# Moving the small row transfers, the gate transfers and the normalisation to other engines, with q and k held in blocks of two tiles

## What was changed

- The four small DMAs from `nmT` to `QT` are issued by ScalarE, one in each of slots 4 to 7 of a tile, where SyncE issued all four in slot 4.
- The store of the gates and their eight loads are issued by SyncE, where ScalarE issued them.
- q and k rows of a whole batch form one ring entry (ring of two), where a pair of tiles did (ring of three). A stored part is one DMA of three parts, where it was three DMAs of six. Loads are then 18 DMAs for a batch, where they were 12. The operand that is held in TensorE is read at a stride of eight elements, where it was four.
- The normalisation goes from two GpSimd operations a batch to four ScalarE activations; the sum of the experts' two halves and the silu product go from GpSimd to VectorE, and one ScalarE copy is dropped.
- The result of layer 0 is written over `x_all`; a new buffer `xk` takes the place that `x_all` had in layer 1.

```diff
+            def load_rows(n, kind):
+                if n >= RING:
+                    sp.wait_ge(ex_psum, NU * RTL * (n - RING + 1))
+                sp.wait_ge(rows_stored[kind], 16 * (n + 1))
+                m, base = (QT, KT)[kind % 2], HALF * (kind // 2)
+                for at, a, b in (((0, 0, 3), (3, 0, 2), (5, 0, 1)), ((0, 0, 3), (3, 1, 3), (5, 2, 3)))[kind % 2]:
+                    r0, r1 = base + HD * at, base + HD * (at + b - a)
+                    of = qk_dram[n % 2, kind, a:b].rearrange("n (d j) s -> (n d) j s", d=HD)
+                    if kind in (0, 3):
+                        for w in range(RTL // WT):
+                            sp.dma_start(woven(m, r0, r1, n, w), of[:, :, WX * w:WX * w + WX]).then_inc(rows_loaded[kind][n % RING], 16)
+                    else:
+                        sp.dma_start(ring(m, r0, r1, n), of).then_inc(rows_loaded[kind][n % RING], 16)
...
-                t = TPB * k + l // NU - 1
-                if l % NU == 4 and 0 <= t < TILES:
-                    sp.wait_ge(ms_emptied, filled("nm", t))
-                    for h in range(NH):
-                        x0 = P * (t % 2) + BLK * h
-                        sp.dma_start(plain(QT, NMROW, AROW, t // 2 % RING)[:, :, x0:x0 + BLK],
-                                     nmT[12 * h:12 * h + 12, :]).then_inc(nm_rows, 16)
                 if 0 <= k + 1 < B:
...
+                    for kind, stored, loaded in ((0, 29, 33), (2, 35, 38), (1, 41, 43), (3, 46, 49)):
+                        if l == stored:
+                            store_rows(k + 1, kind)
+                        if l == loaded:
+                            load_rows(k + 1, kind)
                     if l == 49:
-                        bottom_keys(2 * k + 2)
...
+                        sp.wait_ge(ms_emptied, filled("gT", k + 1))
+                        sp.dma_start(gate_dram[(k + 1) % 2], gT[(k + 1) % 2][0:NE0, :]).then_inc(gate_stored, 16)
+                    if l in (52, 54, 57):
+                        gates_in(k + 1, (52, 54, 57).index(l))
                 if 0 <= k < B:
+                    if l in (10, 18, 22, 30, 35):
+                        gates_in(k, 3 + (10, 18, 22, 30, 35).index(l))
...
@@ ScalarE
+                if 4 <= l % NU < 4 + NH and 0 <= t < TILES:
+                    h = l % NU - 4
+                    if h == 0:
+                        act.wait_ge(ms_emptied, filled("nm", t))
+                    x0 = P * (t % RTL) + BLK * h
+                    act.dma_start(ring(QT, NMROW, AROW, t // RTL)[:, :, x0:x0 + BLK],
+                                  nmT[12 * h:12 * h + 12, :]).then_inc(nm_rows, 16)
...
-                if nxt and l == 49:
-                    act.wait_ge(ms_emptied, filled("gT", k + 1))
-                    act.dma_start(gate_dram[(k + 1) % 2], gT[(k + 1) % 2][0:NE0, :]).then_inc(gate_stored, 16)
-                if nxt and l in (52, 54, 57):
-                    gates_in(k + 1, (52, 54, 57).index(l))
-                if now and l in (10, 18, 22, 30, 35):
-                    gates_in(k, 3 + (10, 18, 22, 30, 35).index(l))
+                if 0 <= k + 2 < B and l in (56, 57, 58, 60):
+                    normalize(k + 2, (56, 57, 58, 60).index(l))
```

More of the change, by code:

```diff
@@ L31 @@
 AROW = NMROW + 3
-RING = 3
-PAIR = 2 * P
+RING = 2
+RTL = 4
+RTX = RTL * P
+WT = 2
+WX = WT * P
 WIN = 64
@@ L41 @@
 V_AT = (9, 10, 12, 13)
+BY_HEAD, BY_TOKEN = "p (q x s) -> p q x s", "p (q s x) -> p q x s"
 LN_EPS = 1e-5
@@ L70, in sem @@
             return ctx.enter_context(nc.semaphore(name))
-        x_all = sb("x_all", [P, TILES, D + 1])
-        x1_all = sb("x1_all", [P, TILES, D])
+        x_all = sb("x_all", [P, TILES, D])
         ident = sb("ident", [P, P])
@@ L127, in build @@
         nt = sb("nt", [P, TILES])
+        nmr = sb("nmr", [P, TILES])
         xn = sb("xn", [P, TPB, D])
@@ L133, in build @@
         parts2 = sb("parts2", [P, 2, 3, S], BF16)
-        QT = sb("QT", [P, RING, NJ * PAIR], BF16)
-        KT = sb("KT", [P, RING, NJ * PAIR], BF16)
+        QT = sb("QT", [P, RING, NJ * RTX], BF16)
+        KT = sb("KT", [P, RING, NJ * RTX], BF16)
         vb = sb("vb", [P, TPB, P])
@@ L182, in build @@
         row_to = sb("row_to", [P, TILES], U32)
+        xk = sb("xk", [P, TILES, D + 1])
         Tt0 = sb("Tt0", [P, CG, P])
@@ L235, in build @@
         gate_dram = nc.dram_tensor("gate_scratch", (2, NE0, S), F32).ap()
-        qk_dram = nc.dram_tensor("qk_scratch", (2, 4, NROW // HD, P, S), BF16).ap()
+        qk_dram = nc.dram_tensor("qk_scratch", (2, 4, 3, P, S), BF16).ap()
         k_dram = nc.dram_tensor("k_scratch", (INNER, KPAD), F32).ap()
@@ L288, in build @@
         ff_psum = sem("ff_psum")
-        ff_taken = sem("ff_taken")
+        fB_taken = sem("fB_taken")
         f_sum = sem("f_sum")
         f_tanh = sem("f_tanh")
-        th_one = sem("th_one")
         sg_ready = sem("sg_ready")
         valsT_ready = sem("valsT_ready")
-        top_loaded = [sem(f"top_loaded{n}") for n in range(2 * RING)]
-        keys_loaded = [sem(f"keys_loaded{n}") for n in range(RING)]
+        rows_loaded = [[sem(f"rows_loaded{kind}{r}") for r in range(RING)] for kind in range(4)]
         rows_stored = [sem(f"rows_stored{n}") for n in range(4)]
-        bottom_loaded = [sem(f"bottom_loaded{n}") for n in range(RING)]
         gate_loaded = [sem(f"gate_loaded{n}") for n in range(3)]
@@ L397, in build, with ring, woven @@
                 MS_ORDER["nm", TPB * k + l // NU - 1] = len(MS_ORDER)
[L399 to L403, removed]
+        def ring(m, r0, r1, n):
+            return m[r0:r1, n % RING, :].rearrange("p (j x) -> p j x", j=NJ)
+        def woven(m, r0, r1, n, w):
+            return m[r0:r1, n % RING, :].rearrange("p (w j x) -> p w j x", w=RTL // WT, j=NJ)[:, w, :, :]
         def filled(what, n):
@@ L460, in _ @@
             xv = d["x"].rearrange("(t p) d -> p t d", p=P)
-            sp.dma_start(x_all[:, 0:TPB, 0:D], xv[:, 0:TPB, :]).then_inc(s_x0, 16)
+            sp.dma_start(x_all[:, 0:TPB, :], xv[:, 0:TPB, :]).then_inc(s_x0, 16)
             for to, of in W0_LOADS:
@@ L464, in _ @@
             for a, b in ((4, 12), (12, 22), (22, 32)):
-                sp.dma_start(x_all[:, a:b, 0:D], xv[:, a:b, :]).then_inc(s_x, 16)
+                sp.dma_start(x_all[:, a:b, :], xv[:, a:b, :]).then_inc(s_x, 16)
             sp.wait_ge(rows_set, 1)
@@ L476, in store_rows @@
             def store_rows(K, kind):
-                side = kind % 2
                 sp.wait_ge(split_step, 14 * K + (4, 11, 7, 14)[kind])
[L479 to L508, removed]
+                sp.dma_start(qk_dram[K % 2, kind].rearrange("n p s -> p n s"),
+                             (parts, parts2)[kind // 2][:, kind % 2, :, :]).then_inc(rows_stored[kind], 16)
@@ new lines, in gates_in @@
+            def gates_in(K, i):
+                n = 8 * K + i
+                if n >= 3:
+                    eo = 2 * ((n - 3) % 8) + 1
+                    sp.wait_ge(ff_psum, NX * ((n - 3) // 8) + eo + 2)
+                if i == 0:
+                    sp.wait_ge(gate_stored, 16 * K + 16)
+                sp.dma_start(xg[n % 3][:, :, :],
+                             gate_dram[K % 2, 2 * i:2 * i + 2, :].rearrange("e s -> (e s)").partition_broadcast(P))\
+                    .then_inc(gate_loaded[n % 3], 16)
@@ L652, in _ @@
                                    pattern=[[-1, P]], channel_multiplier=1).then_inc(s_pool0, 1)
[L654 to L666, removed]
             pool.memset(g18[:, :, NE0:NE0 + 2], 0.5).then_inc(s_pool0, 1)
@@ L702, in split @@
                     if K:
-                        pool.wait_ge(rows_stored[side], 3 * 16 * K)
+                        pool.wait_ge(rows_stored[side], 16 * K)
                     pool.tensor_copy(h, f[:, :]).then_inc(split_step, 1)
@@ L717, in reorder @@
                 if K and part == 0:
[L718 to L722, removed]
+                    pool.wait_ge(rows_stored[2 + side], 16 * K)
+                to_form, of_form = ((BY_HEAD, BY_TOKEN), (BY_TOKEN, BY_HEAD))[side]
+                pool.tensor_copy(parts2[:, side, part, :].rearrange(to_form, q=TPB // WT, s=BLK),
+                                 parts[:, side, part, :].rearrange(of_form, q=TPB // WT, s=BLK)).then_inc(split_step, 1)
             def split_max(t):
@@ L756, in _ @@
                 t = TPB * k + l // NU - 1
-                if was and l == 0:
-                    pool.wait_ge(f_tanh, k)
-                    pool.tensor_scalar(th[:, :], th[:, :], 1.0, None, ALU.add).then_inc(th_one, 1)
                 if l % NU == 1 and 0 <= t < TILES:
                     split_max(t)
[L762 to L766, removed]
                 if now and l in LXG:
@@ L810, in _ @@
                     layer1_constants()
[L811 to L815, removed]
             pool.wait_ge(ms_emptied, filled("back", B - 1))
@@ L827, in _ @@
                       allow_small_or_imprecise_dtypes=True).then_inc(poolB, 1)
```

(100 more changed lines are left out.)

29 lines of the change are left out of this document (1 added, 28 removed).

## What the kernel has to compute

```python
xn = layernorm(x)
s = attention(xn)            # 16 heads of 8, softmax over 512 positions of a head's own block
g = silu(xn + sum_e gate[e] * (xn @ Wr[e].T + br[e]) + shared)   # top 2 of 16 experts
x1 = x + s * g
```

## The kernel as it stood

| | |
|---|---|
| median time | 1113.92 us |
| profiled execution, own time | 1110.22 us |
| profiled execution, span | 1108.4 us |
| PE busy | 817.0 us (74%) |
| DVE busy | 669.8 us (60%) |
| ACT busy | 538.8 us (49%) |
| POOL busy | 549.1 us (50%) |
| mean granted TensorE clock | 0.876 |

### Profiler output for the unedited kernel

How to read it: one execution, slowest core, us unless ns; L and a number is a source line. 1 busy time by engine, 2 the same in 40 slices (tenths; PEclk the granted TensorE clock), 3 DMA queues, 4 the chain that set the end, 5 groups by cost and what they waited for, 6 DMA issues and landing times.

```text
span 1108.4 us, 18410 instructions
## 1 busy us (share of the span) xinstructions
PE 817.0 (74%) x6570; PEld 399.5 (36%) x6570; DVE 669.8 (60%) x1245; ACT 538.8 (49%) x1043; POOL 549.1 (50%) x661
## 2 busy tenths in 40 slices
PE   1288698698796996987986986574487556888891
PEld 1032132132232322321321321462255344777681
DVE  5656466466565664664674771558989835343337
ACT  1216455465463563654653666343365453666452
POOL 2749257356375573583592522286346762212222
PEclk9999699699898797896996999586789967999996
DMA  6697937838838659469269300100000387787332
GB/s 191 158 196 170 164 83 197 128 106 199 122 133 187 85 152 192 79 171 172 79 169 166 88 30 1 10 1 1 1 0 0 87 228 199 204 253 209 106 93 76
DMA packets 198893, 135.45 MB, mean 122 GB/s; under 512 B 73353, under 2 KB 185890, under 8 KB 198690
## 3 DMA queue, kind: packets, MB, share of 16 engines
q1 hardware_dynamic: 187298, 96.45, 40.8%
q10 hardware_dynamic: 9472, 33.82, 10.6%
q0 software_dynamic: 2048, 4.21, 1.0%
HBM read 97.79 MB, written 36.27 MB: 121 GB/s over the span
## 4 chain that ended last, share of the span: by engine, by line
PE 42%; DVE 18%; issue 14%; POOL 13%; DMA 9%; ACT 4%; SPq 1%; DVEq 0%; ACTq 0%; POOLq 0%
PE AV L981 9%; PE MX L943 8%; DMA Tt<-k_scratch 4%; PE FF L971 4%; DVE nmax L1628 3%; POOL xg L751 3%; DMA gate_scratch<-gT 3%; POOL xs_scratch L899 3%; PE MX L1230 2%; DVE U L1852 2%; PE MX L1129 1%; POOL parts L721 1%; PE MX L1292 1%; PE MB L990 1%; PE MA L1222 1%
## 5 line engine op out<-in xcount | busy, mean ns | idle before, releaser
L1628 DVE TENSOR_REDUCE nmax<-MX 128x1 f32<-128x512 f32 x512 | 334.6, 683 | 231.1 <-PE MX L943 229.5
L1344 ACT ACTIVATE E<-EX 128x512 f32<-128x512 f32 x512 | 289.4, 598 | 260.0 <-PE EX L956 243.2
L956 PE MATMUL EX<-QT,KT 51*128 51x512 bf16 x512 | 190.7, 421 | 62.5 <-issue 46.1
L943 PE MATMUL MX<-KT,QT 48*128 48x512 bf16 x512 | 193.5, 423 | 51.2 <-DVE nmax L1628 27.7
L751 POOL TENSOR_TENSOR xg<-xg,xnT 128x512 f32<-128x512 f32 x128 | 162.2, 1276 | 13.3 <-DMA xg<-gate_scratch 13.3
L981 PE MATMUL AV<-E,vp 128*32 128x512 f32 x1024 | 148.8, 655 | 1.0 <-ACT E L1344 1.0
L971 PE MATMUL FF<-xg,w_r 64*128 64x512 f32 x256 | 134.0, 603 | 7.5 <-POOL xg L751 6.7
L972 PE MATMUL MA<-xg,w_r 64*128 64x512 f32 x256 | 134.5, 605 | 0.0
L943 PEld LDWEIGHTS MX<-KT,QT 48*128 48x128 bf16 x512 | 48.4, 114 | 218.7 <-DVE nmax L1628 144.9
L782 POOL TENSOR_TENSOR vals<-OT,rden 128x128 f32<-128x128 f32 x32 | 13.1, 409 | 212.3 <-DVE rden L1636 212.3
L915 POOL DMA_INDIRECT moe_scratch<-route_buf,row_to x32 | 31.2, 974 | 111.9 <-DVE route_buf L1922 104.6
(11 more groups left out here) (287 smaller groups left out, 1468.1 us busy)
## 6 DMA issues: line engine op xcount, KB each, us to landing
xg<-gate_scratch ACTq DMA_DIRECT2D x64, 512.0 KB, 4.5
Tt<-k_scratch SPq DMA_DIRECT2D x16, 1024.0 KB, 8.7
qk_scratch<-parts SPq DMA_DIRECT2D x32, 384.0 KB, 4.8
qk_scratch<-parts SPq DMA_DIRECT2D x32, 256.0 KB, 4.8
eab<-ea_scratch SPq DMA_DIRECT2D x16, 512.0 KB
QT<-qk_scratch SPq DMA_DIRECT2D x32, 192.0 KB, 5.4
QT<-qk_scratch SPq DMA_DIRECT2D x16, 384.0 KB, 7.7
KT<-qk_scratch SPq DMA_DIRECT2D x16, 384.0 KB, 6.7
```

Of the source, the lines that this page charges most:

```text
L943: pe.matmul(MX[n % 2][:, :], head(QT, 0, NROW, t, h)[:, P * c:P * c + P], plain(KT, 0, NROW, t // 2 % RING)[:, :, x0:x0 + BLK], start=True ...
L956: pe.matmul(EX[n % 2][:, :], head(KT, HALF, AROW, t, h)[:, P * c:P * c + P], plain(QT, HALF, AROW, t // 2 % RING)[:, :, x0:x0 + BLK], star ...
L1344: act.activation(E[:, a % 2, h, :], EX[n % 2][:, :], ACT.Exp, scale=float(HD) ** -0.5).then_inc(e_ready, 1)
L1628: dve.tensor_reduce(nmax[t % 2][:, :, :].rearrange("p h c -> p (h c)")[:, u:u + 1], MX[G % 2][:, :], AX.X, ALU.max, negate=True).then_inc( ...
```

## Forecast, written ahead of the run

TensorE was taken to set layer 0's pace. Stop 6.3, ScalarE's wait for the gates' store 2.1 and clock 4 gave 12 us a batch; after costs about 6.5 stay, 45 to 50 in all: 1066 us, 8 in 10 within 1028 to 1102.

## Timing with the edit

Slower: a run takes 6.1% more time than it did.

The kernel after takes 1182.88 us (median of four runs, 1179.87 to 1192.72), the kernel before beside it 1115.76 us. The ratio is 1.061 (95% interval 1.054 to 1.068): 6% slower. The profiled execution of after took 1192.72 us, with a span of 1190.6 us.

A forecast was written before the change was run, and what follows sets the result against it.

The forecast's parts named there:

- The stop of TensorE once a batch: Layer 0: EX held 6.3 us a batch because the maxima's small transfers queue on SyncE behind key loads; moving them removes it.
- The cost of the move: Small transfers issued on ScalarE alternate with exponentials and go out later: 0.5 to 1.5 us a tile, about 3.5 a batch.
- The clock: After the stop TensorE runs at its lower clock, from 352 to 372 us: a loss of 4 us a batch to regain.
- The gates on SyncE: Gates wait behind the last key loads, six issues, and their store; their first product may hold an expert for 2 us.
- The wider stride: The held operand of TensorE is read at a wider stride; taken as free.
- The way to the other side that was named: Maxima 3 us late every tile, 96 us against 87 gained, VectorE adds 5: 1128 us; chance of slower 0.10.

## Review

### Why the prediction was wrong

The main cause of the slowdown is that the router's gates were put at the end of a queue in which every store of q or k rows is followed by a load that waits for it, and that these waits grew from two a batch with 10 us in all to four with 27 us: every store is now followed by its own load before the next store goes out, and most stores stand behind loads of a whole batch. With one load moved behind the gates the kernel took 1152.04 us instead of 1182.88, a ratio to before of 1.029 instead of 1.061, and the experts' waits for their gated inputs fell from 40.3 to 4.8 us. So this place in the queue is about half of the loss. What is left over before, 44 us by the two traces and some 32 us by the ratio, is a start 23 us later, batches 1.4 us longer (10 us), and an end 11.5 us longer, most of which is TensorE at its lower clock (0.54 instead of 0.99 after the last `th`).

Point by point:

- **The stop of TensorE once a batch, put at 6.3 us and seen behind SyncE's queue.** The place was read rightly: the small transfers left late because SyncE waited for stores. The step that failed is what their removal is worth. The prediction added 6.3 + 2.1 + 4 to 12 us a batch, 87 us in all; of this 6.3 + 4, less 3.5 of cost, belong to the small transfers. With only these moved to ScalarE a batch was 1.4 us shorter where 6.8 were due, and the whole time unchanged (ratio 0.995, 0.988 to 1.001). The exponentials' matmuls (`EX`) still waited 47 us where they had waited 62, 28 of them for the moved transfers themselves, which landed late.
- **The cost of the move, put at 0.5 to 1.5 us a tile.** The mechanism was right, the size close: 43 us of waits over about 30 tiles in after, 1.4 us each. It was set against a gain that was far smaller.
- **The clock, put at 4 us a batch to be won back.** Over the seven batches the granted clock was 0.90 before, 0.88 after, and 0.92 with the small transfers moved alone, so little came back. The reading was also off: in the stop that the prediction read the clock had fallen before TensorE stood still: from 351.95 us on a matmul of scores took 0.63 us, where one at 348.0 us had taken 0.40, and the stop began at 354.7 us. So removing the stop need not have kept the clock up. At the end of layer 0 the clock is 0.50 instead of 0.99 for some 30 us in the traces compared. The prediction had nothing there, and whether the change is the cause is open: TensorE had gone through the same two waits ahead of that point (0.57 and 1.05 us before, 0.56 and 1.05 us with the small transfers moved alone), and the clock fell in the second only.
- **The gates on SyncE, put at 2 us a batch.** This term was half of its size: experts waited 25.5 us over the seven batches, 3.6 us each, and with one load moved behind the gates a batch took 78.0 us instead of 82.0. The prediction named what the gates wait behind (the last key loads, six issues, and the store), but gave it no lengths; in one batch the wait for the keys' store was 9.6 us, the issues 4.7 us and the landing of the gates' own store 7.0 us.
- **The start, not in the sum at all.** The prediction multiplied by batches and never followed the chain before batch 0, where nothing hides it: the first `MX` came 21 us and the first expert 30 us later, 31 of the 82 us between the traces. Of this about 3.4 us are not the chain but the clearing of a larger `KT` (13.7 us against 10.3). That a store lands later behind whole-batch loads is seen in the landings, 2.9 us without a load ahead and 7.3 to 10.2 us behind one; taking the loads out from between the stores brought the first `MX` from 74.0 to 66.9 us.
- **The wider stride, taken as free.** Wrong: copies 1876 ns against 1009, weight loads 141 ns against 109. In the full change it was not seen in the time, since blocks of one tile gave the same (1190.01 us), but with the loads moved behind the stores the blocks of one tile were 41 us faster (1166.19 against 1206.75 us), an edit that also changes the number and the rows of the loads.
- **The way to the other side that was named**, small transfers 3 us late in every tile and 1128 us, had the direction but not the mechanism: they were 1.4 us late a tile, and the loss was 67 us where this way gave 14.

Open: why the end of layer 0 ran at the lower clock in all seven traces with the small transfers on ScalarE and not in the one trace of before, some 9 us of TensorE's time, and how much of the start is owed to whole-batch loads rather than to their order. The engine moves of the normalisation and of the silu product were not tried alone; TensorE's waits for VectorE fell after the change (14.5 to 10.5 us over 375 us), so no cost of them is seen.

### What to carry to other kernels

When a transfer moves to another queue, write down that queue's waits in order up to the moved one, with the landing times that the new sizes give, and do this once for a middle batch and once for the start. A wait that is taken off the path is worth what the next one leaves, not its own length: move it alone and measure. Small urgent transfers suffered here from a burst of large ones on another queue, so the spacing of large loads is part of the schedule. And one trace of each kernel does not tell whether a stretch at the lower clock belongs to the change: look at more than one execution of before.

### What the runs showed of the hardware

- A transfer of 3 KB on ScalarE's queue, which carries nothing larger, took 12.3 us to land after SyncE had issued 3 MB of loads in the 17 us before.
- A store of 384 KB landed in 2.9 us with nothing ahead of it on its queue, and in 7.3 to 10.2 us behind 768 KB of loads with rows of 512 or 1024 bytes.
- Issuing one of the small transfers took ScalarE 0.74 us, and the next exponential started only when it was over; issuing a load of gates, 170 times as large, took it 0.33 us.
- Weights of 48 x 128 in bf16 loaded in 109 ns at a stride of four elements and 141 ns at eight.
- At the end of layer 0 about the same matmuls ran at a granted clock of 0.99 in one trace and of 0.50 in another, and took 22.9 or 31.6 us. Ahead of the point where the two part, TensorE had waited 0.57 and 1.05 us in one and 0.56 and 1.05 us in the other, so these waits alone do not decide the level.
